# Attention and feed-forward results brought to token order by queue transposes of float16 planes, with shifted exponentials and a later inner projection

**Trace summary.** How to read it: one execution, slowest core, us unless ns; L and a number is a source line. 1 busy time by engine, 2 the same in 40 slices (tenths; PEclk the granted TensorE clock), 3 DMA queues, 4 the chain that set the end, 5 groups by cost and what they waited for, 6 DMA issues and landing times.

```text
span 358.6 us, 7340 instructions
## 1 busy us (share of the span) xinstructions
PE 345.0 (96%) x2202; PEld 156.3 (44%) x2202; DVE 234.3 (65%) x421; ACT 255.2 (71%) x496; POOL 133.1 (37%) x152
## 2 busy tenths in 40 slices
PE   6889999999999999999999999999999999999794
PEld 3333443334444444444444444444444444444471
DVE  7979957546848484857575767666676746354671
ACT  1268886778787878787878787878787868685643
POOL 4202420365471626252535343535344444222610
PEclk9999999999999999999999999999999999999998
DMA  5400220143543535344444444444444444413422
GB/s 170 153 13 3 59 60 0 39 138 90 163 76 120 115 119 109 127 98 136 88 146 88 147 88 147 88 147 88 147 88 147 88 141 97 132 46 117 147 60 58
DMA packets 63963, 36.61 MB, mean 102 GB/s; under 512 B 52966, under 2 KB 53544, under 8 KB 63816
## 3 DMA queue, kind: packets, MB, share of 16 engines
q1 hardware_dynamic: 62196, 33.70, 36.0%
q0 software_dynamic: 192, 2.25, 1.7%
q10 hardware_dynamic: 1556, 0.43, 0.5%
HBM read 2.74 MB, written 4.46 MB: 20 GB/s over the span
## 4 chain that ended last, share of the span: by engine, by line
PE 89%; DVE 5%; ACT 2%; issue 2%; POOL 1%; DMA 0%; SPq 0%; DVEq 0%; ACTq 0%; POOLq 0%
PE ps_o L583 32%; PE ps_s L533 25%; PE ps_c L646 4%; PE ps_a L611 3%; PE ps_c L591 3%; PE ps_a L629 2%; PE ps_c L653 2%; PE ps_c L499 2%; PE ps_b L629 2%; PE ps_b L630 2%; PE ps_a L632 2%; PE ps_a L630 2%; PE ps_b L632 2%; ACT probs L785 1%; PE ps_o L568 1%
## 5 line engine op out<-in xcount | busy, mean ns | idle before, releaser
L805 ACT ACTIVATE probs<-ps_s 128x1024 f32<-128x1024 f32 x128 | 130.3, 1031 | 10.8 <-PE ps_s L533 8.3
L583 PE MATMUL ps_o<-probs,xn 128*64 128x512 f32 x512 | 118.0, 599 | 0.0
L533 PE MATMUL ps_s<-lo_hi,hi_lo 64*128 64x512 f16 x256 | 76.7, 378 | 0.0
L533 PE MATMUL ps_s<-hi_lo,lo_hi 64*128 64x512 f16 x256 | 75.9, 378 | 0.0
L1066 DVE CAST h_hi<-h 128x512 fp32r<-128x512 f32 x58 | 31.0, 534 | 50.8 <-ACT h L828 50.8
L583 PEld LDWEIGHTS ps_o<-probs,xn 128*64 128x64 f32 x512 | 33.5, 136 | 66.6 <-issue 61.9
L438 POOL TENSOR_TENSOR lnstat<-lnstat,minus_half 128x8 f32<-128x8 f32 x32 | 60.1, 1878 | 2.5
L444 POOL TENSOR_TENSOR hl<-xn,hl 128x512 f16<-128x512 f32 x16 | 18.6, 1163 | 89.8 <-DVE hl L1047 89.8
L533 PE MATMUL ps_s<-hi_lo 64*128 64x512 f16 x128 | 48.1, 376 | 0.0
L533 PE MATMUL ps_s<-lo_hi 64*128 64x512 f16 x128 | 48.1, 376 | 0.0
L1071 DVE TENSOR_TENSOR h_lo<-h,h_hi 128x512 fp32r<-128x512 f32 x58 | 40.2, 694 | 5.9
(11 more groups left out here) (172 smaller groups left out, 615.9 us busy)
## 6 DMA issues: line engine op xcount, KB each, us to landing
wsel<-table SPq DMA_DIRECT2D x64, 257.0 KB, 2.3
lo_hi<-hi_lo SPq DMA_DIRECT2D x32, 128.0 KB, 2.3
out_h<-y_out SPq DMA_DIRECT2D x16, 256.0 KB, 2.7
stage<-in_experts POOLq DMA_DIRECT2D x1, 2064.0 KB, 8.2
hi_lo<-hl SPq DMA_TRANSPOSE x16, 3.2
yn_t<-hl SPq DMA_TRANSPOSE x15, 3.1
shared_sb<-in_shared POOLq DMA_DIRECT2D x1, 129.0 KB, 7.9
mlp_rows<-mr_part SPq DMA_DIRECT2D x1, 128.0 KB, 2.3
```

What stands on the lines that cost most here:

```text
L533: m = pe.matmul(ps_s[:, c % 2, f * HALF:(f + 1) * HALF], keys[f][:, c * P:(c + 1) * P], queries[f][:, f * HALF:(f + 1) * HALF], start=(n = ...
L583: m = pe.matmul(ps_o[f * D:(f + 1) * D, :], xn[:, q, c * D:(c + 1) * D], probs[:, c, f * HALF:(f + 1) * HALF], start=(c == 0), stop=(c == ...
L805: act.activation(probs[:, c, :], ps_s[:, c % 2, :], ACT.Exp, scale=float(D) ** -0.5, accum_out=denom[:, q, c:c + 1]).then_inc(s_exp, 1)
```

**Timings so far.**

| what | value |
|---|---|
| time, median of 3 (range) | 360.53 us (360.46 to 360.62) |
| profiled execution | 360.4 us, span 358.6 us |
| TensorE (PE) busy | 345.0 us, 96% |
| ScalarE (ACT), VectorE (DVE), GpSimd (POOL) busy | 71%, 65%, 37% |
| chain that ended last, by engine | PE 89%, DVE 5%, ACT 2% |
| context matmul, L583 | 118.0 us in 512 |
| exponential, L805 | 1031 ns each |
| power for the root, L438 on POOL | 1878 ns each |
| windows of 18 us between 95 and 185 us | PE busy 18.00 us in each, DVE 11.65 to 11.94 us |

**Task.**

```python
h = tok_mlp(x)                        # (16, 1024, 64) from token ids: LayerNorm, GELU, two matrices
h = h + attn(layernorm(h))
h = h + ffn(layernorm(h), route_id)

def attn(inputs):                     # 16 batches, 1024 tokens, 64 features, one head, q = k = v
    scores = einsum('bnd,bmd->bnm', inputs, inputs) / sqrt(64)
    return einsum('bnm,bmd->bnd', softmax(scores), inputs)

def ffn(x, route_id, Wi, bi, Wr, br, Ws, bs, Wo, bo):   # hidden width 128, 2 layers, 16 experts
    h = relu(x @ Wi.T + bi)
    for l in range(2):                # each group of 256 tokens has one expert
        h = relu(h @ Ws[l].T + bs[l] + h @ Wr[l, e].T + br[l, e] + h)
    return h @ Wo.T + bo
```

**Change tried.** The context is split by VectorE into two float16 planes (value and rest) straight from `ps_o`; a transfer on the SyncE queue transposes both, GpSimd adds them, and VectorE multiplies by the reciprocal of the denominator. The outer product's result is split likewise, scaled by 1/1024, transposed by the queue, its low plane added to the residual on GpSimd and its high plane by VectorE a turn later. The last batches keep the transposes on TensorE. The exponent gets a bias of -8, which cancels in the softmax. TensorE's turn has `inner` behind the first two chunks of context instead of in front of the second scores group; the other engines' turns are ordered anew.

```diff
@@ -348,6 +367,21 @@
                 sp.dma_start_transpose(yn_t[:, :, :].rearrange("p s (j t) -> p (s j) t", t=P),
                                        hl2[:, :, :].rearrange("p s k -> p (s k)")).then_inc(s_ynt, 16)
 
+            def turned_out(b):
+
+                wait(sp, s_out, b)
+                wait(sp, s_y_lo, b + 1)
+                sp.sem_inc(s_turned, 1)
+                sp.dma_start_transpose(y_turned[:, :, :].rearrange("p s (j t) -> p (s j) t", t=P),
+                                       y_part[:, :, :].rearrange("p s k -> p (s k)")).then_inc(s_yturned, 16)
+
+            def turned_ctx(b):
+
+                wait(sp, s_ctx, b + 1)
+                sp.sem_inc(s_turned, 1)
+                sp.dma_start_transpose(ctx_turned[:, :, :].rearrange("p s (j t) -> p (s j) t", t=P),
+                                       ctx_part[:, :, :].rearrange("p s k -> p (s k)")).then_inc(s_ctx_turned, 16)
+
             def select(b, q):
 
                 wait(sp, s_h3, 4 * (b - 1))
@@ -371,13 +405,17 @@
                     sp.wait_ge(s_table, TABLE_STEPS)
                 if has(-2):
                     select(i - 2, q)
+                if has(-1):
+                    turned_ctx(i - 1)
+                if has(-4):
+                    turned_out(i - 4)
                 later = has(1) and not (isinstance(i, int) and i == 0)
                 if later:
                     turned(i + 1, 1 - q)
+                if later:
+                    swap(i + 1, 1 - q)
                 if has(-4):
                     store(i - 4, q)
-                if later:
-                    swap(i + 1, 1 - q)
                 if has(-1):
                     turned_y(i - 1)
 
...
@@ -463,9 +502,27 @@
                 rstd(0, n1, b)
                 low_x(b, b)
 
+            def add_ctx(b):
+
+                wait(pool, n2["cen"], b)
+                wait(pool, s_ctx_turned, b * 16 + 16)
+                pool.tensor_tensor(by_half(ctx_n[:, :]), by_place(0, ctx_turned), by_place(1, ctx_turned), ALU.add)\
+                    .then_inc(s_ctx_sum, 1)
+
+            def add_low(b):
+
+                wait(pool, s_mid, b + 1)
+                pool.wait_ge(s_yturned, b * 16 + 16)
+                pool.tensor_tensor(by_half(batch(h_all, b)), by_half(batch(h_all, b)), by_place(1), ALU.add)\
+                    .then_inc(s_y_added, 1)
+
             def turn(i, q, has):
                 if has(1) and not (isinstance(i, int) and i == 0):
                     low_x(i + 1, 1 - q)
+                if has(-1):
+                    add_ctx(i - 1)
+                if has(-4):
+                    add_low(i - 4)
                 if has(-1):
                     rstd(1, n2, i - 1)
                     low_y(i - 1)
...
@@ -691,28 +747,27 @@
                     scores(i, q, 0)
                 if has(-1):
                     context(i - 1, 1 - q, LATE)
+                if has(0):
+                    scores(i, q, 1)
+                    context(i, q, (0, 1))
                 if has(-2):
                     inner(i - 2)
                 if has(0):
-                    scores(i, q, 1)
-                if has(-1):
-                    ctx_transposes(i - 1)
+                    scores(i, q, 2)
                 if has(-3):
                     wait(pe, s_h1, 2 * (i - 1))
                     layer2(i - 3, 1 - q, (ps_a, ps_b))
                 if has(0):
-                    scores(i, q, 2)
-                    context(i, q, EARLY)
-                if has(-3):
-                    wait(pe, s_ctxn, i)
-                    outer(i - 3, ps_c)
-                if has(0):
+                    context(i, q, (2, 3))
                     scores(i, q, 3)
                 if has(-3):
-                    y_transposes(i - 3, ps_c)
+                    wait(pe, s_y, i - 3)
+                    outer(i - 3, ps_c)
                 if has(-2):
                     wait(pe, s_h3, 4 * (i - 2))
                     layer1(i - 2, q, (ps_a, ps_b))
+                if isinstance(i, int) and i == B1:
+                    y_transposes(B - 4, ps_c)
 
             pipeline(pe, turn, *MAIN_LOOP)
             bank = [ps_s[:, s, f * HALF:(f + 1) * HALF] for s in range(2) for f in range(2)]
...
@@ -802,7 +857,7 @@
                         wait(act, s_rden, i - 1)
                     wait(act, s_score, 8 * i + c + 1)
                     wait(act, s_pv, 8 * (i - 1) + c + 1)
-                    act.activation(probs[:, c, :], ps_s[:, c % 2, :], ACT.Exp, scale=float(D) ** -0.5,
+                    act.activation(probs[:, c, :], ps_s[:, c % 2, :], ACT.Exp, scale=float(D) ** -0.5, bias=exp_shift[:, :],
                                    accum_out=denom[:, q, c:c + 1]).then_inc(s_exp, 1)
 
...
@@ -853,20 +911,20 @@
                     exps(i, q, 0)
                 if has(2) and not begun:
                     square(n1, xsq, i + 2)
+                if has(0):
+                    exps(i, q, 1)
                 if has(-2):
                     inner_relus(i - 2)
                 if has(0):
-                    exps(i, q, 1)
+                    exps(i, q, 2)
+                if has(-3):
+                    relus2(i - 3, 1 - q, (ps_a, ps_b))
                 if has(-1):
                     square(n2, ysq, i - 1)
-                if has(-3):
-                    relus2(i - 3, 1 - q, (ps_a, ps_b))
                 if has(0):
-                    exps(i, q, 2)
+                    exps(i, q, 3)
                 if has(-3):
                     add_bo(i - 3, ps_c[:, :])
-                if has(0):
-                    exps(i, q, 3)
                 if has(-2):
                     relus1(i - 2, q, (ps_a, ps_b))
 
@@ -1084,19 +1142,44 @@
             def low2(b, g, n):
                 rest(b, g, n, h2, h2_hi, h2_lo, s_h2_hi, s_h2_lo)
 
-            def result(b, q, bank, x_m):
-
-                wait(dve, s_ytt, b + 1)
-                wait(dve, s_mid, b + 1)
+            def split_y(b):
+
+
+                wait(dve, s_y, b + 1)
+                wait(dve, s_yturned, b * 16)
+                dve.tensor_scalar(y_part[:, 0, :], y_t[:, :], 1.0 / Y_SCALE, None, ALU.mult).then_inc(s_y_hi, 1)
+                wait(dve, s_y_hi, b + 1)
+                dve.scalar_tensor_tensor(y_part[:, 1, :], y_part[:, 0, :], -Y_SCALE, y_t[:, :], ALU.mult, ALU.add)\
+                   .then_inc(s_y_lo, 1)
+
+            def result_turned(b, q):
+
+                wait(dve, s_y_added, b + 1)
                 if not isinstance(b, int) or b >= 2:
                     dve.wait_ge(s_store[q], (b - q) * 8)
+                for f in range(2):
+                    m = dve.scalar_tensor_tensor(by_half(y_out[:, q, :])[:, f], by_place(0)[:, f], Y_SCALE,
+                                                 by_half(batch(h_all, b))[:, f], ALU.mult, ALU.add)
+                m.then_inc(s_out, 1)
+
+            def result(b, q, bank, x_m):
+
+                wait(dve, s_ytt, b - B + 5)
+                wait(dve, s_mid, b + 1)
+                dve.wait_ge(s_store[q], (b - q) * 8)
                 dve.tensor_tensor(by_half(y_out[:, q, :]), halves(bank), by_half(x_m), ALU.add)\
                    .then_inc(s_out, 1)
 
             def ctx_out(b):
                 wait(dve, s_pv, 8 * (b + 1))
-                wait(dve, s_ctxt, b)
                 dve.tensor_copy(ctx_t[:, :], ps_o[:, :]).then_inc(s_ctx, 1)
+
+            def ctx_parts(b):
+                wait(dve, s_pv, 8 * (b + 1))
+                wait(dve, s_ctx_turned, b * 16)
+                dve.tensor_copy(ctx_part[:, 0, :], ps_o[:, :]).then_inc(s_ctx_hi, 1)
+                wait(dve, s_ctx_hi, b + 1)
+                dve.tensor_tensor(ctx_part[:, 1, :], ps_o[:, :], ctx_part[:, 0, :], ALU.subtract).then_inc(s_ctx, 1)
 
             def attended(b, q):
 
@@ -1104,9 +1187,13 @@
                 wait(dve, s_exp, 8 * (b + 1))
                 dve.reciprocal(rdenom[:, :], denom[:, q, :]).then_inc(s_rden, 1)
                 wait(dve, s_rden, b + 1)
-                wait(dve, s_ctxt, b + 1)
-                rd = rdenom[:, :].rearrange("p (f j) -> p f j", f=2).unsqueeze(3).to_broadcast([P, 2, NT // 2, D])
-                dve.tensor_tensor(by_half(ctx_n[:, :]), halves(ps_c[:, :]), rd, ALU.mult).then_inc(s_ctxn, 1)
+                if isinstance(b, int) and b == B1:
+                    dve.wait_ge(s_ctxt, 1)
+                    rd = rdenom[:, :].rearrange("p (f j) -> p f j", f=2).unsqueeze(3).to_broadcast([P, 2, NT // 2, D])
+                    dve.tensor_tensor(by_half(ctx_n[:, :]), halves(ps_c[:, :]), rd, ALU.mult).then_inc(s_ctxn, 1)
+                else:
+                    wait(dve, s_ctx_sum, b + 1)
+                    dve.tensor_tensor(tiles(ctx_n[:, :]), tiles(ctx_n[:, :]), over_d(rdenom[:, :]), ALU.mult).then_inc(s_ctxn, 1)
                 wait(dve, s_ctxn, b + 1)
                 dve.tensor_tensor(batch(h_all, b), batch(h_all, b), ctx_n[:, :], ALU.add).then_inc(n2["cen"], 1)
 
...
@@ -1125,23 +1210,27 @@
                 if has(2) and not begun:
```

(42 more changed lines are left out.)

**Forecast.** A new ring of waits through VectorE was taken to bound the turn: its terms sum to 19.5 us against 18.35, taken as about +1.0 a turn, 12 us over twelve, less some 3 for filling and draining: 369 us, range 356 to 377.

**Effect.** Slower: a run takes 13.8% more time than it did.

The changed kernel takes 410.01 us (408.51 to 411.93) against 360.52 us for the kernel before: a ratio of 1.1378, 95% interval 1.1355 to 1.1401. It is 49.5 us slower, where 369 us was forecast. The profiled execution has a span of 408.8 us against 358.6.

A forecast was written before the change was run, and what follows sets the result against it.

The forecast's parts named there:

- TensorE stops being the limit, and waits in front of the next context: In the loop, TensorE, busy throughout before, would show idle time before context(0, 1), released by VectorE; no size given.
- the split of y at the end of VectorE's turn: VectorE's turn ends with norm_y and split_y, which hang on inner; split_y was counted as 1.15 us of the closed path.
- the ring of 19.5 us over TensorE: Closed path of waits from reading the context accumulator, through context(0, 1), inner and VectorE's row: 19.5 us against 18.35.
- two chunks of context: TensorE's first two chunks of the next context, behind the accumulator's reading: 1.8 us.
- inner to its relus: TensorE's inner projection, now behind context(0, 1), to the end of its relus: 2.1 us.
- from there to the sum of squares: After inner's relus: two exponentials 2.05 us, relus2 1.4 and square 0.65.
- the sum of squares to the end of norm_y: Stretch after the square and before split_y: 4.65 us, taken from the kernel before.
- hidden: Work added in the queues, on GpSimd and on VectorE would be hidden, but for a new ring from the order.
- some of that overlaps: Allowance on the 19.5 us sum against 18.35: about +1.0 us a turn, 12 us over twelve turns.
- less some 3 us for filling and draining: Turns at the loop's start and end would take some 3 us off the 12 us added over twelve turns.

**Why the prediction was wrong.**

The main cause: the new order, with the work that the change puts on VectorE and on SyncE's queue, closes a ring through VectorE's program. VectorE reads the context accumulator out as the last thing of a long row (root, norm_y, split of y, splits of the second layer, centring), and that row cannot start before the reading one turn earlier has come back as the attended residual. Two limbs lead there: directly, over the queue and GpSimd's sum; and over TensorE, because VectorE's program has the first splits of the first layer in front of the residual, and these wait for the inner projection, which stands behind the next context. Two neighbouring turns measure 21.58 and 22.07 us, the first closed over the queue, the second over TensorE, where TensorE needed 18.35 us before. Of the twelve full turns, eight show no wait for GpSimd's sum in front of the residual, and four do. With the order alone opened (the split of y a turn later in VectorE's idle time, the next context behind layer 2, the weight transfers off the front of the queue) and all transfers kept, the kernel took 370.6 us instead of 410.0. The other 10 us were not taken apart.

- **Right: TensorE stops being the limit, and waits in front of the next context.** It stood idle there for 33.6 us in 14 places, released by VectorE, after none before. But a cure at that place alone does little: with the next context moved behind layer 2 this wait fell to 0.4 us, and the kernel still took 398.4 us.
- **Right: the split of y at the end of VectorE's turn is in the ring.** Moved into VectorE's idle time a turn later, the kernel took 399.5 us; with the whole feed-forward output back on TensorE, 387.5 us.
- **Wrong: the ring of 19.5 us over TensorE was mis-sized.** Its path was the forecast one, but in the turn of 22.07 us the forecast's terms came out so: two chunks of context 2.60 us, forecast 1.8; inner to its relus and the start of VectorE's splits behind them (high1) 3.04, forecast 2.1; from there to the sum of squares 4.92, forecast 4.1; split of y 1.92, forecast 1.15. One came out shorter: the sum of squares to the end of norm_y 4.03, forecast 4.65, since half of the first layer's splits no longer lies in it. The first two are mostly the clock: a TensorE that waits 3.4 us came back at a granted clock of 0.63. The last two long ones are VectorE beside GpSimd (the sum of squares waited for VectorE's row, not for ScalarE's exponentials and relus, by which the forecast had reckoned): an operation with two SBUF inputs that takes 0.69 us took 1.2 to 1.7 us when GpSimd's operation had begun before it or with it (the centring 1.21, the low plane of the first layer 1.66, the product with the reciprocal 1.57). The second half of the split of y took 1.53 us each of twelve times, always beside GpSimd; with the split moved a turn later it took 1.52 to 1.53 us eleven times beside GpSimd and 0.69 us the one time without. Durations of the kernel before were put in for stretches that the change itself slows.
- **Wrong: one limb was left out.** The context's way over the queue was called hidden. In the turn of 21.58 us it is the limb that closes the ring: 1.5 us behind the four weight transfers on SyncE's queue (4.4 us from the first issue to the end of the last, with the loads of the expert numbers between them), 3.3 us of transfer, 1.8 us of GpSimd's sum. The transfers in their turn stand behind the transpose of yn, which norm_y and GpSimd's low plane release, so that from one context transpose to the next the queue takes 21.2 us without the split of y, the second layer's splits, the centring and the reading. When the split of y left VectorE's row, the context's wait grew to 2.8 us, and the turn fell only to what the queue allows, 20.6 to 20.9 us. With the context alone back on TensorE the kernel took 385.6 us.
- **Wrong: "some of that overlaps" and "less some 3 us for filling and draining".** The sum of 19.5 us, 1.15 above the old turn, was taken as 1.0 us a turn, though the pieces of a ring follow each other; 3.3 us a turn were measured, 39.9 us over twelve. Filling and draining cost 10.3 us more instead of 3 us less: in the turn from batch 1 to batch 2, the first context transpose with company on the queue is issued at 84.24, 5.2 us after the context was split (78.99), behind yn's transpose and the weight transfers.
- **Not foreseen: the new order costs something by itself.** With both results back on TensorE and only the order and the exponent's bias kept, the kernel took 375.2 us, 14.9 us above the kernel before; TensorE's pieces in it are 0.83 us a turn longer, of which 0.32 us lie in the outer product and 0.19 us in front of layer 2, where TensorE waits for inner's relus. So the parts do not add up: undoing the context gains 24.4 us, the output 22.5 us, both 34.8 us.

The Trainium skill, page "SBUF — State Buffer", section "Who interferes with whom", says that a VectorE instruction with two SBUF inputs contends with a GpSimd instruction that reads SBUF, that the port pair which the two share is an exclusive lock, and that the order of issue decides who blocks. The trace agrees: the low plane of 1.66 us begins at 238.47, GpSimd's addition runs from 238.41 to 239.58, and the low plane ends 0.55 us behind it, at 240.13. No run here took the collisions away and nothing else, so that their share of the 49.5 us is not shown.

**What to carry to other kernels.**

When work leaves the engine that sets the time, follow every closed path through the in-order programs of the others, from one use of a single-buffered accumulator or of a place in a queue to the next, and compare the longest with the bottleneck's turn; a limb over a queue counts with its place in that queue. Sum such a ring with durations as they will be beside the new neighbours, and don't take overlap off it. And put what nobody waits for (a split, a selection) into the idle time of the turn after, not at the end of a turn in front of what everybody waits for.

**What the runs showed of the hardware.**

- With a bias read from a tile the exponential was longer: the median is 1114 ns against 1025 ns, with the same 128x1024 operand; eight per turn are 0.7 us of ScalarE. The Trainium skill, page "ScalarE: Activation LUTs", section "What ACT_TABLE_LOAD costs", gives about 93 ns for each per-partition pointer operand; the trace agrees with 89 ns.
- The transposes of 128x1024 float16 on the queue landed 3.0 to 3.4 us (context) and 3.0 to 3.7 us (output) after their issue, about what yn's took before (median 3.1). What cost more was their place in the queue: behind the four weight transfers the context waited 1.1 to 5.2 us for its issue, and 0.1 us in the run that issues those transfers later in the turn (split at 210.26, issued at 210.36).
- Behind an idle stretch of 2.4 us in front of the context TensorE's granted clock stayed at 1.00 (210.00 to 214.90), behind one of 3.4 us it was 0.63 over the next 4.3 us. Over the whole kernel the mean was 0.965, and 1.000 in the run with the order opened. The slower matmuls lay inside the ring, so the idle time cost more than itself.
